# A message-passing kernel whose first stage leaves its common grid of steps: each engine's half turn is written out in an order of its own

## The chip, the cores and the metric

The kernel runs on one core of one Trainium2 chip. A core has TensorE (PE; its weight loads are PEld), VectorE (DVE), ScalarE (ACT), GpSimd (POOL) and SyncE (SP), which here only issues DMAs. The metric is the time of one execution on the device in microseconds; lower is better.

## The reference, cut to what matters

Two graph layers over the same edges, each with a layer norm behind it:

```python
x = _layernorm(x + L0(x, edge_attr_16, edge_attr_4, ...))   # attention over edges, 50000 nodes, 25000 edges
x = _layernorm(x + L1(x, edge_attr_4, edge_attr_8, ...))    # gated convolution over edges
```

L0 normalises the rows of both ends of an edge, projects them to messages, multiplies them by radial weights `rbf @ W_rbf` and the edge's harmonics (a tensor product of scalars and 3-vectors), and gets from that the attention logits (leaky ReLU, then `alpha_dot`) and the values (`sigmoid(val_s)`, `val_v * sigmoid(val_s @ Wg)`), with a second tensor product and an output projection. A softmax over the edges with one destination and a sum by destination follow. For a node without edges L0 gives the node itself, so the first stage computes for every node both norms and L1's self part (`s @ Wsc_s`, `v @ Wsc_v`, SiLU, gates), and later stages overwrite the nodes that have edges.

## The kernel before, in words

Three stages follow one another. Only the first one is touched. It handles 50 edge groups of 512 edges (`TG` = 4 tiles of 128) and 100 node groups of 512 nodes, in 25 turns of a loop; a turn `i` has two edge groups (`u` = 0, 1) and four node groups (`n` = 0 to 3). Buffers exist twice, by `u` or by `n % 2`. An edge group `u` has PSUM banks 3u to 3u+2, the node groups share banks 6 and 7. All data is float32.

The engines run freely and meet only at semaphores: each operation adds to one when it is done, and `wait_ge` of its reader waits for it (`new`: this group's; `wait_old`: the one that last used the same buffer). `new_node` and `wait_old_node` do so for node groups. What an engine does is strictly its program order. That order comes from one helper, `interleaved` (line 87), the same for all five: a turn has 20 places; an edge group's 13 steps stand at every second place, the second group 9 places behind the first; a node group has 13 steps at successive places, 5 places behind the one before. A step beyond place 20 falls into the next turn. Each engine defines `step(i, u, k)` and `node_step(i, n, j)` and does at a place whatever it has there.

The work of an edge group, in the order of its dependences, with the tiles by which the profile names it:
- POOL gathers the rows of both ends (`xg`, L502; four issues for the source, four for the destination). SP stores the destination rows (`xd_rows`), loads indices, `rbf_rep`/`y_rep` and four broadcasts `ybc`.
- DVE sums and centres (`sums` L713, `z` L718) and forms `r`; ACT squares (`sq_s`, `sq_v`); DVE reduces (`ssq`); POOL takes the root (`rstd`); DVE scales (`z` L735, L738).
- PE transposes `z`; ACT copies out `zs`, `zvs`, `zvd`; PE forms messages; ACT copies out `msgs`, `msgv`; PE forms radial weights from `r`, one bank at a time; DVE multiplies (`p_s`, `p_vs`, `p_next`, `p_prev`, `p_vv0`, all L706).
- PE forms logits and values from them; ACT copies out `lv` and takes a Sigmoid (`m_s`); DVE applies the slope (`lv` L753), `valv` and `m_s`; PE forms the gate; ACT takes a Sigmoid (`gate`) and copies four rows; DVE adds, gates and multiplies (`valv`, `m_vs` to `m_prev`).
- PE forms the output (L582 to L589, 4 + 16 matmuls of 128 rows); ACT copies its scalars (`h_sb` L651); DVE forms `uy` and adds it into `h_sb`, which frees the banks; ACT issues the store of `h_sb`.

A node group: SP loads `xn`; DVE takes statistics (L788 to L798); POOL the root `r`; DVE `shift` (L802); ACT scales into `x1n` and stores it; PE transposes it; ACT copies out `Ts`, `Tv`; PE multiplies (L609, L610); ACT takes SiLU (`gates` L679); DVE gates (`gv`), adds (`un`), takes statistics (L811 to L830); POOL the root; DVE `shift` (L833); ACT scales into `outn` and stores it.

Sigmoid and Silu lie in different tables of ACT, so a table load is put in where one follows the other; Copy, Identity and Square cause none between them.

Of the kernel before, what the change touches and what calls it, by code (L numbers as in the profile page):

```python
# [10 lines left out]
P = 128  # L11
# [4 lines left out]
TG = 4  # L16
# [70 lines left out]
def interleaved(eng, iters, edge_step, node_step):  # L87

    def turn(i, first=False, last=False):
        for place in range(20):
            for back in (1, 0):
                if (first and back) or (last and not back):
                    continue
                at = place + 20 * back
                for u in range(2):
                    if (at - 9 * u) % 2 == 0 and 0 <= at - 9 * u < 26:
                        edge_step(i - back, u, (at - 9 * u) // 2)  # L100
                for n in range(NODE_GROUPS):
                    if 0 <= at - 5 * n < 13:
                        node_step(i - back, n, at - 5 * n)

    turn(0, first=True)
    with eng.Fori(1, iters) as i:
        turn(i)
    turn(iters, last=True)


# [29 lines left out]
def build(nc, x, given, records, edge_ids, dst_grid, next_grid, before_mask, weights, vectors, ident, head_mask, out):  # L140
# [14 lines left out]
    with ExitStack() as top:  # L155
# [219 lines left out]
        with ExitStack() as ctx:  # L375
# [15 lines left out]
            primed = sem("primed")  # L391

# [7 lines left out]
            with nc.Block() as block:  # L400
# [34 lines left out]
                def _(sp):  # L435
# [12 lines left out]
                    def step(i, u, k):  # L448
                        if k == 2:
                            sp.wait_ge(x_in[u], 128 * i + 128)  # L450
                            sp.dma_start(xd_rows[bass.ds(2 * i + u, 1)].rearrange("a p f -> (a p) f"),
                                         xg[u][:, TG:2 * TG, :].rearrange(flat)).then_inc(xd_out[u], 16)
                            load_idx(i + 1, u)
                            sp.wait_ge(s0["r_ready"], new(i, u))
                            load_rbf(i + 1, u)
                            cols = bass.ds(i * CHUNK + u * GROUP, GROUP)
                            wait_old(sp, s0["prod_sb"], i, u)
                            for n, (row, rows, rep) in enumerate(((Y0, 1, 128), (YX, 3, 32), (YX + 1, 3, 32), (YX + 2, 3, 32))):
                                sp.dma_start(ybc[u][0:rows * rep, n, :],
                                             edge_rows[row:row + rows, cols].unsqueeze(0).broadcast_to([rep, rows, GROUP])  # L460
                                             ).then_inc(y_in[u], 16)
                        if k == 11:
                            sp.wait_ge(s0["a_sb"], new(i, u))
                            sp.dma_start(a_rows[:, bass.ds(i * CHUNK + u * GROUP, GROUP)], gate[u][96:100, :]).then_inc(a_out[u], 16)

                    def node_step(i, n, j):
                        u, turns = n % 2, 2 * i + n // 2
                        if j == 0:
                            wait_old_node(sp, sn["x1_ready"], i, n)
                            sp.dma_start(xn[u][:].rearrange(flat), node_rows(x, i, n)).then_inc(xn_in[u], 16)  # L470
# [13 lines left out]
                    interleaved(sp, ITERS, step, node_step)  # L484
# [9 lines left out]
                def _(pool):  # L494
# [11 lines left out]
                    def step(i, u, k):  # L506
                        if k == 1:
                            pool.wait_ge(s0["ssq_ok"], new(i, u))
                            pool.tensor_tensor(rstd[u][:].rearrange("p k n -> p (k n)"), ssq[u][:].rearrange("p k n -> p (k n)"), half[:],  # L509
                                               ALU.pow).then_inc(s0["rstd_ok"], 1)  # L510
                        if k == 3:
                            pool.wait_ge(s0["z_ready"], new(i, u))
                            gather(i + 1, u, (0,))
                        if k == 4:
                            pool.wait_ge(xd_out[u], 16 * i + 16)
                            pool.sem_inc(go, 1)
                            gather(i + 1, u, (1,))

                    def node_step(i, n, j):
                        u, turns = n % 2, 2 * i + n // 2  # L520
                        if j == 2:
                            pool.wait_ge(sn["x1_q"], new_node(i, n))
                            pool.tensor_tensor(r1[u][:], q1[u][:], half[:, 0:TG], ALU.pow).then_inc(sn["x1_rstd"], 1)
                        if j == 10:
                            pool.wait_ge(sn["u_q"], new_node(i, n))
                            pool.tensor_tensor(r2_[u][:], q2[u][:], half[:, 0:TG], ALU.pow).then_inc(sn["u_rstd"], 1)  # L526
# [4 lines left out]
                    interleaved(pool, ITERS, step, node_step)  # L531
# [4 lines left out]
                def _(pe):  # L536
# [8 lines left out]
                    def step(i, u, k):  # L545
                        if k == 3:
                            pe.wait_ge(s0["z_ready"], new(i, u))
                            wait_old(pe, s0["hs_sb"], i, u)
                            wait_old(pe, s0["hv_sb"], i, u)
                            for bank, c, n, done in ((0, 0, 128, "zT_s"), (1, 128, 96, "zT_vs"), (2, 224, 96, "zT_vd")):  # L550
                                if bank == 2:
                                    wait_old(pe, s0["gate_sb"], i, u)
                                    wait_old(pe, s0["a_sb"], i, u)
                                pe.sem_inc(go, 1)
                                for t in range(TG):
                                    last = pe.transpose(E(u, bank)[0:n, t * P:(t + 1) * P], z[u][:, t, c:c + n], id_sb[:])
                                last.then_inc(s0[done], 1)
                        if k == 4:
                            job(i, u, 0, ["zs_sb"], [(W("msg_s"), zs[u][:])], "msgs_ps")
                            job(i, u, 1, ["zvs_sb", "zvd_sb"],  # L560
                                [(W("msg_v_src"), zvs[u][:]), (W("msg_v_dst"), zvd[u][:])], "msgv_ps")
                            job(i, u, 2, ["r_ready"], [(W("rbf_s"), r80[u][:])], "w_s")
                        if k == 5:
                            job(i, u, 0, ["msgs_sb"], [(W("rbf_vs"), r80[u][:])], "w_vs")
                        if k == 6:
                            job(i, u, 1, ["msgv_sb"], [(W("rbf_vv1_next"), r80[u][:])], "w_next")
                            job(i, u, 2, ["p_s"], [(W("rbf_vv1_prev"), r80[u][:])], "w_prev")
                            job(i, u, 0, ["p_vs"], [(W("rbf_vv0"), r80[u][:])], "w_vv0")
                        if k == 8:
                            job(i, u, 2, ["p_prev", "p_vv0"], [(W("av_s"), p_s[u][:]), (W("av_dotv"), p_vv0[u][:])], "av_ps")  # L570
                            job(i, u, 1, ["p_next"], [(W("val_v_sv"), p_s[u][:])], "svy_ps")
                        if k == 9:
                            job(i, u, 0, [], [(W("val_v_vs"), p_vs[u][:]), (W("val_v_next"), p_next[u][:]),
                                              (W("val_v_prev"), p_prev[u][:])], "valv_ps")
                            job(i, u, 2, ["lv_sb", "sig_sb"], [(W("gate_a"), lv[u][:])], "gate_ps")
                        if k == 11:
                            pe.wait_ge(s0["ms_sb"], new(i, u))
                            pe.wait_ge(s0["svy_sb"], new(i, u))
                            pe.wait_ge(s0["valv_sum"], new(i, u))
                            o = out_tiles(u)  # L580
                            for t in range(TG):
                                pe.matmul(o[:, t, 96:192], m_s[u][:, t * P:(t + 1) * P], W("out_s"), start=(t % 2 == 0), stop=False,  # L582
                                          skip_group_check=True)
                            pe.wait_ge(s0["prod_sb"], new(i, u))
                            for t in range(TG):
                                e = slice(t * P, (t + 1) * P)
                                pe.matmul(o[:, t, 96:OUT0], m_dot[u][:, e], W("out_dotv"), start=False, stop=False, skip_group_check=True)
# [5 lines left out]
                    def node_step(i, n, j):  # L593
                        u, turns = n % 2, 2 * i + n // 2
                        if j == 6:
                            pe.wait_ge(sn["x1_ready"], new_node(i, n))
                            wait_old_node(pe, sn["gv_ready"], i, n, back=1)
                            for bank, c, width, done in ((6, 0, P, "T_s"), (7, CS, 96, "T_v")):
                                pe.sem_inc(go, 1)
                                for t in range(TG):  # L600
                                    last = pe.transpose(psum[bank][0:width, t * P:(t + 1) * P], x1n[u][:, t, c:c + width], id_sb[:])
# [1009 lines left out]
```

## Time and profile before

| | |
|---|---|
| median of 3 executions | 3269.19 us (3266.0 to 3271.73) |
| profiled execution, time and span | 3266.72 us, 3264.9 us |
| mean granted TensorE clock | 0.828 |
| busy PE / DVE / ACT / POOL | 2622.7 / 2095.3 / 1497.9 / 1488.7 us |
| instructions PE / DVE / ACT / POOL | 13118 / 6509 / 3212 / 1382 |
| DMA | 412.18 MB, 126 GB/s mean |

A share of busy time over the whole span mixes three stages. The first stage fills the first half. The granted clock is a share of full speed: 1.0 is 2.4 GHz, 0.5 is 1.2 GHz.

### The profile page before, as it was taken

The page shows a single profiled execution, that of the slowest core. Times are in us where ns is not written, and L with a number is a line of the kernel's source. Part 1 is how long each engine was busy: PE and PEld are TensorE (multiplying, and loading weights), DVE is VectorE, ACT ScalarE, POOL GpSimd, SP SyncE. Part 2 cuts the span into 40 slices and gives each one's busy share as a digit, 9 for nine tenths or more (in the row PEclk, how much of TensorE's full clock was granted, in tenths as well). Part 3 has the DMA queues.
Part 4 walks back from the last instruction along what each step waited for, and adds up shares of the span by engine and source line. Part 5 has one row for each costly group of instructions (what it writes and reads, how often), then busy time and mean ns, then how long its engine had stood idle before and what let it go on. Part 6 is the DMA issues. An engine that isn't in the chain of part 4 may idle for free. (4 is left out here: it accounts for less than half of the span.)

```text
span 3264.9 us, 51793 instructions
## 1 busy us (share of the span) xinstructions
PE 2622.7 (80%) x13118; PEld 1916.0 (59%) x13118; DVE 2095.3 (64%) x6509; ACT 1497.9 (46%) x3212; POOL 1488.7 (46%) x1382
## 2 busy tenths in 40 slices
PE   1878878887887888888836777777749999999996
PEld 1546545555554655555525666666637777777774
DVE  2777877777777787787745444444426666666664
ACT  1655665665665566566513222222214444444442
POOL 3544544554454454455303333333335555555554
PEclk9888998998898899899856555555569999999998
DMA  5444544444454454445513333333234444444443
GB/s 171 134 141 129 155 133 140 147 147 136 137 156 133 134 159 135 132 146 151 115 46 113 102 111 108 111 112 113 98 88 118 123 127 129 130 130 131 131 131 67
DMA packets 263809, 412.18 MB, mean 126 GB/s; under 512 B 90418, under 2 KB 106456, under 8 KB 263554
## 3 DMA queue, kind: packets, MB, share of 16 engines
q1 hardware_dynamic: 171298, 239.85, 25.2%
q0 software_dynamic: 49280, 73.66, 9.5%
q10 hardware_dynamic: 43200, 98.32, 7.7%
q8 instruction: 11, 0.18, 0.0%
q14 instruction: 20, 0.16, 0.0%
HBM read 274.14 MB, written 152.10 MB: 131 GB/s over the span
## 5 line engine op out<-in xcount | busy, mean ns | idle before, releaser
L542 PE MATMUL banks<-r,w_sb 80*96 80x512 f32 (+1 forms) x500 | 289.7, 700 | 202.2 <-DVE p_s L706 200.2
L526 POOL TENSOR_TENSOR r<-q,half 128x4 f32<-128x4 f32 x100 | 113.4, 1134 | 551.2 <-DVE q L830 550.6
L1007 POOL DMA_INDIRECT x<-x1d,tidx x200 | 197.3, 986 | 312.2 <-ACT x1d L1077 264.5
L542 PEld LDWEIGHTS banks<-r,w_sb 80*96 80x96 f32 (+1 forms) x500 | 89.1, 191 | 352.5 <-DVE p_s L706 244.7
L502 POOL DMA_INDIRECT xg<-in_x,sidx x208 | 208.5, 1002 | 152.5 <-DVE z L738 58.4
L1136 DVE SCALAR_TENSOR_TENSOR uu<-xd,banks 128x320 f32<-128x320 f32 x100 | 44.2, 484 | 318.1 <-PE banks L1053 318.1
L1244 POOL DMA_INDIRECT xg<-x,sidx x208 | 204.4, 982 | 71.6 <-issue 60.6
L502 POOL DMA_INDIRECT xg<-in_x,didx x208 | 204.6, 984 | 57.7 <-issue 57.7
L1260 POOL DMA_INDIRECT out_rows<-od,tidx x200 | 198.8, 994 | 66.1 <-issue 66.1
L1035 PE MATMUL banks<-agg,sel 128*128 128x164 f32 x400 | 162.3, 508 | 79.7 <-ACT agg L1065 79.2
L1065 ACT ACTIVATE agg<-banks 128x164 f32<-128x164 f32 x200 | 61.5, 308 | 341.0 <-PE banks L1035 311.8
L1376 ACT ACTIVATE agg<-banks 128x192 f32<-128x192 f32 x200 | 66.8, 334 | 307.8 <-PE banks L1333 307.8
L664 ACT ACTIVATE x1n<-xn,shift,r 128x160 f32<-128x160 f32 x400 | 175.1, 511 | 67.5 <-DVE shift L802 66.5
L509 POOL TENSOR_TENSOR rstd<-ssq,half 128x16 f32<-128x16 f32 x50 | 145.0, 2900 | 100.2 <-DVE ssq L730 100.1
L1278 PE MATMUL banks<-hid,w_sb 128*128 128x512 f32 (+1 forms) x400 | 187.8, 592 | 0.0
L687 ACT ACTIVATE outn<-un,shift,r 128x160 f32<-128x160 f32 x400 | 175.1, 511 | 18.9 <-DVE shift L833 18.3
L1035 PEld LDWEIGHTS banks<-agg,sel 128*128 128x128 f32 x400 | 108.0, 315 | 113.1 <-ACT agg L1065 113.1
L609 PE MATMUL banks<-w_sb,Ts 128*128 128x96 f32 x800 | 160.9, 284 | 7.1 <-ACT Tv L674 7.1
L1254 POOL TENSOR_TENSOR r<-q,half 128x4 f32<-128x4 f32 x50 | 54.9, 1098 | 244.3 <-DVE q L1462 244.3
L610 PE MATMUL banks<-w_sb,Tv 96*128 96x96 f32 x800 | 161.6, 285 | 0.0
L609 PEld LDWEIGHTS banks<-w_sb,Ts 128*128 128x128 f32 x800 | 130.8, 201 | 52.1 <-ACT Ts L672 35.4
L1033 PE MATMUL banks<-e,sel 128*128 128x164 f32 x400 | 149.8, 477 | 13.2 <-DVE sel L1117 13.2
(233 smaller groups left out, 7794.6 us busy)
## 6 DMA issues: line engine op xcount, KB each, us to landing
ybc<-edge_rows SPq DMA_DIRECT2D x250, 192.0 KB, 4.5
ybc<-edge_rows SPq DMA_DIRECT2D x150, 256.0 KB, 4.0
xn<-in_x SPq DMA_DIRECT2D x100, 320.0 KB, 3.8
x<-x1n ACTq DMA_DIRECT2D x100, 320.0 KB, 3.1
out_rows<-outn ACTq DMA_DIRECT2D x100, 320.0 KB, 2.8
dline<-dst_line SPq DMA_DIRECT2D x100, 256.0 KB, 3.6
xd_rows<-xg SPq DMA_DIRECT2D x50, 320.0 KB, 2.2
h_rows<-h_sb ACTq DMA_DIRECT2D x50, 320.0 KB, 2.3
```

Of the source, the lines that this page charges most:

```text
L502: pool.indirect_dma_start(out=xg[u][:, side * TG + t, :], out_offset=None, in_=x, in_offset=bass.IndirectOffsetOnAxis(ap=idx[:, t:t + 1], ...
L542: last = pe.matmul(E(u, bank)[0:w.shape[1], 0:GROUP], w, rhs, start=(n == 0), stop=(n == len(mms) - 1))
L609: pe.matmul(o[:, 0:96], Ts[u][:, e], W("self_s"), start=True, stop=False, skip_group_check=True)
L610: last = pe.matmul(o[:, 96:192], Tv[u][:, e], W("self_v"), start=False, stop=True, skip_group_check=True)
L664: last = nc.scalar.activation(x1n[u][:, t, :], xn[u][:, t, :], ACT.Identity, scale=r1[u][:, t:t + 1], bias=shift1[u][:, t:t + 1])
L687: last = nc.scalar.activation(outn[u][:, t, :], un[u][:, t, :], ACT.Identity, scale=r2_[u][:, t:t + 1], bias=shift2[u][:, t:t + 1])
L1007: pool.indirect_dma_start(out=x1, in_=x1d[u][:, t, :], in_offset=None, out_offset=bass.IndirectOffsetOnAxis(ap=tidx[u][:, t:t + 1], axis=0 ...
L1033: pe.matmul(o, sel[u][:, 0, t, :], e[u][:, t, :], start=True, stop=False)
L1035: pe.matmul(o, sel[u][:, 1, t, :], prev, start=False, stop=True).then_inc(s3["agg_ps"], 1)
L1244: pool.indirect_dma_start(out=xg[u][:, t, :], out_offset=None, in_=x1, in_offset=bass.IndirectOffsetOnAxis(ap=sidx[u][:, t:t + 1], axis=0) ...
L1260: pool.indirect_dma_start(out=out, in_=od[u][:, t, :], in_offset=None, out_offset=bass.IndirectOffsetOnAxis(ap=tidx[u][:, t:t + 1], axis=0 ...
L1278: pe.matmul(B(u, bank)[0:w.shape[1], 0:GROUP], w, rhs, start=True, stop=True).then_inc(s4[done], 1)
```

## The change

`interleaved` goes. In its place `halves` runs each engine through half turns: in the half turn `(i, u)` one edge group starts. The steps become functions with names, and each engine has a `period` that lists them in its own order. An edge group has four phases: in the half turn in which it starts it is in NORM, in the next in MESSAGE, then ATTEND, then CLOSE; `at(MESSAGE, f)` calls `f` for the group that started one half turn ago. Two node groups start in each half turn; `node(NORM, f, m)` calls `f` for node group `m` (0 or 1) of that pair, and they are passed one by one, so that an engine deals with node 0 and node 1 at different points. Turns 0 to 2 and 25 to 26 are written out, turns 3 to 24 are the loop.

The arithmetic of each operation and its buffers stay. Besides the order: SP's and some other queues get a `sem_inc(go, 1)` after a wait; SP's step 2 is split into `keep_x`, `next_rbf`, `load_y`; `scale_x1` on ACT also waits for `u_ready` of the node group that last used `x1n`. The bodies that are left out below are the old ones with a new name.

```diff
-def interleaved(eng, iters, edge_step, node_step):
-    def turn(i, first=False, last=False):
...
+def halves(eng, iters, behind, half):
+    late = (behind + 1) // 2
+
+    def turn(i):
+        for u in range(2):
+            half(i, u)
+
+    for i in range(late + 1):
+        turn(i)
+    with eng.Fori(late + 1, iters) as i:
+        turn(i)
+    for i in range(iters, iters + late):
+        turn(i)
+
+
+def in_turn(i, u):
+    def at(behind, part, *more):
+        v = u - behind
+        if not isinstance(i, int) or 0 <= i + v // 2 < ITERS:
+            part(i + v // 2, v % 2, *more)
+    return at
+
+
+def node_in_turn(i, u):
+    at = in_turn(i, u)
+
+    def node(behind, part, m):
+        at(behind, lambda i, u: part(i, 2 * u + m))
+    return node
...
+            NORM, MESSAGE, ATTEND, CLOSE = range(4)
...
                 @block.sync
+                    def period(i, u):
+                        at, node = in_turn(i, u), node_in_turn(i, u)
+                        node(NORM, load_nodes, 0)
+                        at(MESSAGE, load_y)
+                        at(NORM, keep_x)
+                        at(NORM, next_rbf)
+                        node(NORM, load_nodes, 1)
+                        at(ATTEND, store_logits)
...
-                    interleaved(sp, ITERS, step, node_step)
+                    halves(sp, ITERS, 3, period)
...
                 @block.gpsimd
+                    def period(i, u):
+                        at, node = in_turn(i, u), node_in_turn(i, u)
+                        node(ATTEND, root_u, 1)
+                        node(MESSAGE, root_x1, 1)
+                        at(MESSAGE, gather_src)
+                        node(NORM, root_x1, 0)
+                        at(NORM, root)
+                        node(MESSAGE, root_u, 0)
+                        at(MESSAGE, gather_dst)
...
                 @block.tensor
+                    def period(i, u):
+                        at, node = in_turn(i, u), node_in_turn(i, u)
+                        at(ATTEND, attend)
+                        node(MESSAGE, node_transpose, 0)
+                        at(MESSAGE, transpose)
+                        at(ATTEND, value)
+                        node(MESSAGE, node_product, 0)
+                        at(MESSAGE, message)
+                        at(ATTEND, gate_product)
+                        node(MESSAGE, node_transpose, 1)
+                        at(MESSAGE, radial)
+                        node(MESSAGE, node_product, 1)
+                        at(MESSAGE, radial_dot)
+                        at(ATTEND, output)
...
                 @block.scalar
+                    def scale_x1(i, n):
+                        u, turns = n % 2, 2 * i + n // 2
+                        act.wait_ge(sn["x1_shift"], new_node(i, n))
+                        wait_old_node(act, sn["u_ready"], i, n)
+                        act.wait_ge(x1_out[u], 16 * turns + 16)
...
+                    def period(i, u):
+                        at, node = in_turn(i, u), node_in_turn(i, u)
+                        at(CLOSE, store)
+                        at(ATTEND, attended)
+                        node(MESSAGE, node_turned, 0)
+                        at(MESSAGE, turned)
+                        at(NORM, squares)
+                        node(MESSAGE, scale_x1, 1)
+                        node(MESSAGE, node_gates, 0)
+                        at(MESSAGE, messages)
+                        node(MESSAGE, store_x1, 1)
+                        at(ATTEND, gates_out)
+                        node(MESSAGE, node_turned, 1)
+                        node(ATTEND, scale_out, 1)
+                        node(NORM, scale_x1, 0)
+                        node(NORM, store_x1, 0)
+                        node(MESSAGE, node_gates, 1)
+                        node(MESSAGE, scale_out, 0)
+                        at(ATTEND, scalars_out)
...
                 @block.vector
+                    def period(i, u):
+                        at, node = in_turn(i, u), node_in_turn(i, u)
+                        at(CLOSE, add_outer)
+                        at(NORM, norm_start)
+                        at(ATTEND, attended)
+                        node(MESSAGE, node_shift, 1)
+                        node(ATTEND, out_shift, 1)
+                        node(NORM, node_norm, 0)
+                        at(NORM, norm_squares)
+                        node(MESSAGE, node_sum, 0)
+                        at(MESSAGE, products)
+                        node(NORM, node_shift, 0)
+                        at(ATTEND, gated)
+                        node(MESSAGE, out_shift, 0)
+                        at(MESSAGE, product_next)
+                        at(NORM, norm_end)
+                        at(MESSAGE, products_left)
+                        node(MESSAGE, node_sum, 1)
+                        node(NORM, node_norm, 1)
```

What the names stand for on ACT and DVE: `store` is the issue of `h_rows`; `attended` is `lv` with the Sigmoid `m_s` on ACT, and `lv`, `valv`, `m_s` (L753 to L760) on DVE; `turned` is `zs`, `zvs`, `zvd`; `messages` is `msgs`, `msgv`; `gates_out` is `gate`; `scalars_out` is `h_sb` L651; `node_turned` is `Ts`, `Tv`; `node_gates` is the Silu `gates`; `scale_x1` and `scale_out` are `x1n` and `outn`. On DVE `norm_start` is L713 to L725, `norm_squares` L729 and L730, `norm_end` L735 and L738, `products` `p_s` and `p_vs`, `product_next` `p_next`, `products_left` `p_prev` and `p_vv0`, `gated` L764 to L770, `add_outer` L775 and L780, `node_norm` L788 to L798, `node_sum` L811 to L830, the shifts L802 and L833. On POOL `root` is `rstd`, `root_x1` and `root_u` are the two `r`.

## Rows read from the trace of the kernel before

**Rows 1.** busy times by stretch: the first stage, one turn, one long turn
```profile
core 0: us, PE busy (x) PEld busy (x) DVE busy (x) ACT busy (x) POOL busy (x), PEclk, DMA share, GB/s
51.30:1660.00 1608.70, 1339.70 (x6500) 878.23 (x6500) 1204.14 (x3600) 961.59 (x1901) 770.20 (x657) 0.89 0.46 139
...
869.23:931.14 61.91, 51.80 (x260) 33.43 (x260) 48.08 (x145) 38.37 (x76) 30.87 (x26) 0.91 0.48 144
1054.41:1121.81 67.40, 57.65 (x260) 39.37 (x260) 48.46 (x146) 38.47 (x76) 30.36 (x26) 0.83 0.44 133
```

**Rows 2.** view of one line, DVE's `sums`: durations min/median/max, first and last start
```profile
L713 DVE TENSOR_REDUCE sums<-xg x50: 670/682/687, 51.3 to 1592.3; 128x8 f32<-128x512 f32 x50
```

**Rows 3.** waits, 300 to 1500 us; total us, times, longest
```profile
PE banks L542 <- DVE p_s L706: 153.7, 19, 8.1
...
DVE uy L775 <- ACT h_sb L651: 108.9, 19, 8.8
```

**Rows 4.** PE's timeline, two turns; start, length, instruction, wait
```profile
871.96 3.73 PE L542 MATMUL banks<-r,w_sb 80*96 80x512 f32 x4 [8.09 <-DVE p_s L706]
...
898.51 1.03 PE L582 MATMUL banks<-w_sb,m_s 128*128 128x96 f32 x8
...
902.95 1.04 PE L601 MATMUL banks<-id_sb,x1n 128*128 128x128 f32 x8
...
1062.37 1.86 PE L582 MATMUL banks<-w_sb,m_s 128*128 128x96 f32 x8
```

**Rows 5.** ACT's table loads by line, 130 to 1560 us; busy us, mean ns
```profile
L641 ACT ACT_TABLE_LOAD x46 | 59.0, 1283 | 0.8
L679 ACT ACT_TABLE_LOAD x46 | 59.0, 1283 | 0.8
```

**Rows 6.** timeline of DVE, the turn from 860 us
```profile
892.33 0.68 DVE L764 TENSOR_TENSOR valv<-valv,banks 96x512 f32<-96x512 f32 x1
...
896.24 0.67 DVE L713 TENSOR_REDUCE sums<-xg 128x8 f32<-128x512 f32 x1
...
904.19 0.69 DVE L706 TENSOR_TENSOR p_s<-msgs,banks 128x512 f32<-128x512 f32 x1
...
907.18 0.56 DVE L775 TENSOR_TENSOR uy<-banks,y_all 128x384 f32<-128x384 f32 x1
907.78 0.56 DVE L780 TENSOR_TENSOR h_sb<-banks,uy 128x384 f32<-128x384 f32 x1
...
911.59 0.61 DVE L811 TENSOR_TENSOR gv<-gates,banks 128x192 f32<-128x192 f32 x2
...
914.61 0.17 DVE L830 TENSOR_SCALAR q<-mv 128x4 f32<-128x4 f32 x1
```

**Rows 7.** timeline of ACT, the same turn
```profile
887.17 0.58 ACT L622 ACTIVATE lv<-banks 128x512 f32<-128x512 f32 x1
887.76 1.28 ACT L641 ACT_TABLE_LOAD   x1
...
892.08 0.62 ACT L646 ACTIVATE gate<-banks 96x512 f32<-96x512 f32 x1
...
895.12 0.34 ACTq L691 DMA_DIRECT2D out_rows<-outn  x1
...
897.61 1.28 ACT L679 ACT_TABLE_LOAD   x1
898.90 0.55 ACT L679 ACTIVATE gates<-banks 128x192 f32<-128x192 f32 x2
899.34 0.63 ACT L629 ACTIVATE sq_s<-z 128x512 f32<-128x512 f32 x1
...
900.60 1.75 ACT L664 ACTIVATE x1n<-xn,shift,r 128x160 f32<-128x160 f32 x4
```

**Rows 8.** DMA issues of the page: KB each, median us to landing
```profile
xn<-in_x SPq DMA_DIRECT2D x100, 320.0 KB, 3.8
```

**Rows 9.** timeline of DVE, first turn
```profile
63.26 0.95 DVE L738 TENSOR_TENSOR z<-xg,rstd 128x768 f32<-128x768 f32 x1
```

More of the change, by code:

```diff
@@ L84, in staggered, with wait_before @@
         turn(i)
-def interleaved(eng, iters, edge_step, node_step):
-    def turn(i, first=False, last=False):
[L93 to L106, printed above, removed]
-        turn(i)
-    turn(iters, last=True)
+def halves(eng, iters, behind, half):
[4 more added lines that the diff above has]
+    for i in range(late + 1):
+        turn(i)
+    with eng.Fori(late + 1, iters) as i:
[13 more added lines that the diff above has]
+    return node
+def wait_before(eng, sem, i, u):
+    eng.wait_ge(sem, 2 * i + u + 1)
 def new(i, u):
@@ L519, in node_step, with root @@
-                    def node_step(i, n, j):
-                        u, turns = n % 2, 2 * i + n // 2
[L521 to L526, printed above, removed]
+                    def root(i, u):
+                        pool.wait_ge(s0["ssq_ok"], new(i, u))
+                        pool.tensor_tensor(rstd[u][:].rearrange("p k n -> p (k n)"), ssq[u][:].rearrange("p k n -> p (k n)"), half[:],
+                                           ALU.pow).then_inc(s0["rstd_ok"], 1)
@@ L543, in job @@
                         last.then_inc(s0[done], 1)
[L545 to L580, printed above, removed]
-                            for t in range(TG):
-                                pe.matmul(o[:, t, 96:192], m_s[u][:, t * P:(t + 1) * P], W("out_s"), start=(t % 2 == 0), stop=False,
-                                          skip_group_check=True)
-                            pe.wait_ge(s0["prod_sb"], new(i, u))
-                            for t in range(TG):
-                                e = slice(t * P, (t + 1) * P)
-                                pe.matmul(o[:, t, 96:OUT0], m_dot[u][:, e], W("out_dotv"), start=False, stop=False, skip_group_check=True)
-                                for m, w in ((m_vs, "out_vs"), (m_next, "out_next"), (m_prev, "out_prev")):
-                                    last = pe.matmul(o[:, t, 0:96], m[u][:, e], W(w), start=False,
-                                                     stop=(t % 2 == 1 and w == "out_prev"), skip_group_check=True)
-                            last.then_inc(s0["h_ps"], 1)
@@ new lines, in node_transpose @@
+                    def node_transpose(i, n):
+                        u, turns = n % 2, 2 * i + n // 2
+                        pe.wait_ge(sn["x1_ready"], new_node(i, n))
+                        wait_old_node(pe, sn["gv_ready"], i, n, back=1)
+                        for bank, c, width, done in ((6, 0, P, "T_s"), (7, CS, 96, "T_v")):
+                            pe.sem_inc(go, 1)
+                            for t in range(TG):
+                                last = pe.transpose(psum[bank][0:width, t * P:(t + 1) * P], x1n[u][:, t, c:c + width], id_sb[:])
+                            last.then_inc(sn[done], 1)
@@ new lines, in squares @@
+                    def squares(i, u):
+                        act.wait_ge(s0["xc_ok"], new(i, u))
+                        if not (isinstance(i, int) and i == 0 and u == 0):
+                            act.wait_ge(s0["ssq_ok"], 2 * i + u + 1)
+                        nc.scalar.activation(sq_s[:, :, :, 0:CS], z[u][:, :, 0:2 * CS].rearrange("p t (s c) -> p t s c", s=2), ACT.Square, scale=CS ** -0.5)
+                        nc.scalar.activation(sq_v[:, :, 0:CV3], xg[u][:, :, CS:D], ACT.Square, scale=CV ** -0.5).then_inc(s0["sq_ok"], 1)
@@ new lines, in attended, with gates_out @@
+                    def attended(i, u):
+                        evict(i, u, "av_ps", "gate_ps", lv, 2, 128, "av_sb")
+                        wait_old(act, s0["h_ps"], i, u)
+                        nc.scalar.activation(m_s[u][64:128, :], E(u, 2)[64:128, :], ACT.Sigmoid).then_inc(s0["sig_sb"], 1)
+                    def gates_out(i, u):
+                        act.wait_ge(s0["gate_ps"], new(i, u))
+                        wait_old(act, s0["valv_sb"], i, u)
+                        act.wait_ge(a_out[u], 16 * i + 16)
+                        nc.scalar.activation(gate[u][0:96, :], E(u, 2)[0:96, :], ACT.Sigmoid).then_inc(s0["gate_sb"], 1)
+                        nc.scalar.activation(gate[u][96:100, :], E(u, 2)[96:100, :], ACT.Copy).then_inc(s0["a_sb"], 1)
@@ new lines, in scalars_out, with store @@
+                    def scalars_out(i, u):
+                        act.wait_ge(s0["h_ps"], new(i, u))
+                        act.wait_ge(h_out[u], 16 * i + 16)
+                        nc.scalar.activation(h_sb[u][:, :, 0:CS], out_tiles(u)[:, :, 96:OUT0], ACT.Copy).then_inc(s0["hs_sb"], 1)
+                    def store(i, u):
+                        act.wait_ge(s0["hs_sb"], new(i, u))
+                        act.wait_ge(s0["hv_sb"], new(i, u))
+                        act.dma_start(h_rows[bass.ds(2 * i + u, 1)].rearrange("a p f -> (a p) f"),
+                                      h_sb[u][:].rearrange(flat)).then_inc(h_out[u], 16)
@@ new lines, in node_gates @@
+                    def node_gates(i, n):
+                        u, turns = n % 2, 2 * i + n // 2
+                        act.wait_ge(sn["o_ps"], new_node(i, n))
+                        wait_old_node(act, sn["u_ready"], i, n)
+                        for m in range(2):
+                            last = nc.scalar.activation(
+                                gates[u][:, 2 * m:2 * m + 2, :],
+                                psum[6 + m][:, 0:2 * MSG].rearrange("p (t f) -> p t f", t=2)[:, :, 0:96], ACT.Silu)
+                        last.then_inc(sn["gates_sb"], 1)
```

489 lines of the change are left out of this document (250 added, 239 removed).

## The prediction

> **What bounds the kernel now.** Only the first stage changes, so I first ask how long it is and whether one engine fills it. The busy times by stretch [rows 1] put it between the first `sums` (51.3 us) and 1660 us: 1608.7 us of a span of 3264.9. In it PE is busy for 1339.7 us, DVE 1204.1, ACT 961.6, POOL 770.2, so no engine fills it. One turn of the loop (two edge groups, four node groups) takes 61.91 us, with 51.80 of PE and 48.08 of DVE; one turn in four takes 67.40 at a lower granted clock (0.83 against 0.91) [rows 1]. `sums` runs 50 times, from 51.3 to 1592.3 us [rows 2], so 49 steps take 1541 us: about 31.5 us for one edge group, which I call a half turn.
>
> Who waits for whom says why [rows 3]. Over 19 turns PE waits 153.7 us for `p_s`, 8.1 us at a time, and DVE waits 108.9 us for ACT's `h_sb`. They take turns: DVE has `gated`, `node_sum` and a new group's `sums` in front of `p_s` while PE stands at its radial product; then PE has the output product in front of everything while DVE stands at `h_sb`. The cause is the order in the queues, not missing capacity. The pause also costs clock: the radial product after it takes 3.73 us for four matmuls, and in the long turn the eight `m_s` matmuls take 1.86 us where they otherwise take 1.03 [rows 4].
>
> **The floors.** Half a turn of work is 24.0 us of DVE and 25.9 of PE, 19.2 of ACT, 15.4 of POOL (halves of [rows 1]). Behind the pause some 6 us of PE work run at about half speed [rows 4], which costs some 3 us a turn; at the high level PE's half is about 24.2. DVE's own waits inside a block (an aggregate for its statistics) bring it to about 25. Nothing is removed from DVE, PE or POOL. So the gain lies between 31.5 and 25 us, and the new orders decide where.
>
> **What ACT gains in work.** Today ACT loads a table twice per group, once for Sigmoid and once for Silu: 46 each in 46 groups [rows 5], because both sigmoids follow each other or come without a Silu between. The new order is Sigmoid (`attended`), Silu (`node_gates` 0), Sigmoid (`gates_out`), Silu (`node_gates` 1): four loads per half turn, two more, each 1.28 us. ACT rises to about 21.9 us busy. It stays below DVE, but two of the four loads lie in the chain below.
>
> **The chain.** I set zero at the start of `add_outer` on DVE and follow one half turn. Costs are start to start, taken where the engine was not kept waiting.
> - DVE `add_outer`: `h_sb` is done 1.16 us after `uy` starts (907.18 to 907.78 + 0.56) [rows 6].
> - ACT's queue begins with `store`, which waits for exactly that. All of ACT's half turn is queued behind it. I take 0.1 for a release between engines, an estimate (`h_sb` starts 0.04 after `uy` has ended, on one engine [rows 6]); the DMA issue itself takes 0.34 [rows 7], and 0.1 passes until the next activation. So `lv` starts at 1.7.
> - `attended`, `node_turned` 0 and `turned` stand together in the old trace too, from `lv` at 887.17 to `gate` at 892.08, with one table load: 4.91 [rows 7]. That gives 6.6.
> - `squares` (899.34 to 900.60) and `scale_x1` (1.75) take 3.0 [rows 7]: 9.6. Table load and two `gates` activations, 897.61 to 898.90 + 0.55: 1.84 [rows 7]. `gates_sb` comes at 11.5.
> - DVE meanwhile needs 7.0 us for its blocks up to `node_norm` 0 (its 25.05 less the 16.45 below and 1.6 of `norm_squares`, two reductions), waits 1.0 for `sq_v` (8.0), does `norm_squares`, and at 9.6 stands at `node_sum` 0, which needs those gates: it waits 1.9, until 11.55.
> - From there DVE has `node_sum` twice, `products`, `gated`, `product_next`, `norm_end`, `products_left`, `node_norm` 1 and two shifts. In the old trace the stretch from `p_s` at 904.19 to the end of `node_sum` (914.61 + 0.08) is 10.50 and holds all of them but one `node_sum` and `gated`, and `add_outer` besides (1.16 at most, 1.1 if the next block overlaps its end). So 10.50 - 1.1 + 3.10 (911.59 to 914.69) + 3.91 (892.33 to 896.24) = 16.4 [rows 6].
>
> 11.55 + 16.45 = **28.0 us per half turn**, and then `add_outer` of the next one starts. The loop is closed: DVE waits 2.9 us in it, ACT waits for `store`.
>
> **What lies beside it.** PE: output product 4.44 us (898.51 to 902.95) [rows 4], of which 3.6 follow `prod_sb` at 19.9, so `h_ps` is there at 23.5 and ACT's `scalars_out`, last in its queue, at about 24.9: 3 us before `add_outer` wants it. The 8.1 us wait is gone, since `p_s` and `p_vs` stand ahead of `gated` on DVE. PE's waits become small: about 2 us at `transpose` (whose banks `add_outer` frees at 1.2), 0.7 at `node_transpose` 1 (which `node_sum` 0 frees at 12.2), 0.5 each at `w_prev` and `output`; 3.7 us in all of 28.0. None is as long as the pauses after which rows 4 show the low clock, so I count the high level (2.4 GHz) throughout. POOL: `gather_dst` is behind `root_u` 0 and ends near 22, the rows land at about 26 if they take the 3.8 us of `xn` [rows 8], and `norm_start` wants them at 29.1. SP: `load_nodes` 1 moves behind `next_rbf` and waits for `scale_x1` 1 at 9.6; its 320 KB are there by 14 for a use at 26. `load_y`, four issues, is queued ahead of `keep_x` but waits for a `prod_sb` of the half turn before. The added wait of `scale_x1` (for `u_ready`) looks back one pair and is 10 us old: nothing. The added `sem_inc` instructions: nothing by the rows (SP has idle time), at most 0.1 us each on a queue that nobody waits for.
>
> **The table load, weighed.** The load after `lv` starts at 887.76, at the very end of `lv` (887.17 + 0.58) [rows 7]: a switch costs 1.3 us with the overlap that it breaks. The Trainium skill (ScalarE: Activation LUTs, "What ACT_TABLE_LOAD costs") adds a drain of 1.38 us to the 1.28. By that page the two switches in the chain would cost 2.8 us more, 30.8 instead of 28.0; the stretch of 4.91 us holds one whole switch and leaves no room for it.
>
> **The sum.** 47 half turns are full. Before: 1608.7 - 47 x 31.5 = 128 us for the ends. After: the first half turn until 66.9 us (15.6: the first `z` ended at 64.2 [rows 9], plus 1.0 for a root that now stands ahead and 1.7 for `node_norm`), the second 19 (DVE without attend and gate), the third 27, then 23 without a new group, and 17 for the last group's attend, output and outer sum: 102 us. So 47 x 3.5 + 26 = 190 us. The profiled execution took 3266.7 us, its span 3264.9; the median of the runs shown is 2.5 us above it. 3266.7 - 190 + 2 = **3078 us**.
>
> **Rivals.**
> - *A second way round binds.* After the first gates ACT has 10.8 us of queue up to the Silu of node 1 (messages, two switches, `node_turned`, `scale_out`, `scale_x1`, each DMA wait), so `gates_sb` comes at 22.3 and DVE's second `node_sum` wants it at 23.2. The margin is only 0.9 us; small waits of ACT for PE beyond it lengthen the period one for one. For it: six of those blocks wait for another engine. Against: each input is done over 1 us ahead. Period 29 to 31, 3125 to 3220, middle 3172. Chance 0.17.
> - *The store does not hold ACT.* If the chain is shorter than I make it, DVE's work is all: 25 us, 47 x 3.0 less, 2937; half way, 3010. Against it: the store's wait is first in the queue. Chance 0.12.
> - *PE falls to the low clock in the pauses of 2 us.* Then it is slower. The long turn shows the price: PE is busy 57.65 us in it against 51.80 [rows 1], 5.9 more, on top of the 3 that the short one loses: 9 us. On 24.2 of work with 2 of pause the half turn is 35 us, 47 x 7 more: 3407. It decides from 32 us per half turn on, where the gain is used up. For it: one turn in four already loses the clock for long. Against: that follows an 8 us pause. Chance 0.05. The Trainium skill (TensorE: Matmul & The Clock Gate, "A second HAM failure mode: psum-queue depth-cycling") states that frequent short idles between groups make the clock swing between its levels; by that page this case would be likelier. In the turn of 61.91 us the mean clock is 0.91 with the 8 us pause in it [rows 1].
> - *Each switch drains as the page says*, 30.8 us, 47 x 2.8 more: 3210. The rows speak against it. Chance 0.02.
> - *The order changes nothing*: a pause like the old one comes back elsewhere, 31.5 us, about 3240 to 3267. Chance 0.03.
>
> **Numbers.** The forecast (period 27.3 to 28.8, 3045 to 3116) has 0.61. Eight in ten lie in 3005 to 3175: half of the shorter case and half of the longer one. A measurement of this kernel tells about 0.2%, 6.5 us. Faster 0.93, within 0.02, slower 0.05.
>
> **What would show it.** `sums` every 28.0 us; `uy` no longer waiting for ACT `h_sb`; instead DVE waits about 1.0 us at `ssq` for `sq_v` and 1.9 at `gv` for `gates`, each half turn; ACT idle some 4 us ahead of `lv`, released by DVE `h_sb`; 200 table loads; PE's longest wait about 2 us, at `z`; granted clock near 1.0 in the stage; nothing new after it. Wrong if ACT does not wait at `lv`, if the clock falls, or if the second `gv` of a half turn waits for `gates`.

## The result, and the profile after

The changed kernel takes 3110.69 us (median of 4, 3103.84 to 3115.08), the kernel before 3269.18. The ratio is 0.951, 95% interval 0.949 to 0.953: 158 us less. The forecast was 3078 us in a range of 3005 to 3175.

The profiled execution took 3103.84 us, its span is 3102.0. Busy times by stretch for the first stage, the rest, and three pieces of one half turn (columns as in [rows 1]; the share before the DMA's is the granted clock):

```profile
51.30:1502.30 1451.00, 1283.27 (x6500) 827.85 (x6500) 1206.69 (x3600) 1077.48 (x1999) 785.32 (x657) 0.97 0.49 154
1502.30:3102.00 1599.70, 1277.92 (x6614) 1033.10 (x6614) 889.45 (x2882) 535.59 (x1311) 710.92 (x712) 0.77 0.38 113
...
860.00:862.00 2.00, 0.66 (x6) 0.69 (x7) 1.83 (x4) 0.25 (x1) 1.82 (x2) 1.00 0.15 37
862.00:864.00 2.00, 2.00 (x9) 1.57 (x8) 2.00 (x5) 1.97 (x3) 1.70 (x2) 0.50 0.63 205
864.00:866.00 2.00, 2.00 (x4) 0.73 (x3) 1.94 (x8) 1.98 (x5) 1.57 (x2) 0.65 0.53 142
```

The stage ends at 1502.3 instead of 1660 us and holds the same work: PE is busy for 1283 of 1451 us, against 1340 of 1609 [rows 1]. Of the 162.9 us by which the profiled executions differ it gives 157.7; the other 5.2 lie in the later stages, which the change does not touch (1599.7 us against 1604.9). DVE's `sums`, as in [rows 2]:

```profile
L816 DVE TENSOR_REDUCE sums<-xg x50: 674/674/686, 51.6 to 1434.0; 128x8 f32<-128x512 f32 x50
```

49 steps take 1382.4 us. The full half turns soon alternate between 28.51 and 28.79 us. Waits from 300 to 1300 us, the view of [rows 3] (total, times, longest):

```profile
ACT lv L693 <- DVE h_sb L892: 173.2, 35, 5.4
...
DVE gv L926 <- ACT gates L762: 48.8, 25, 2.0
...
PE banks L603 <- issue: 47.0, 18, 2.6
...
PE banks L603 <- DVE h_sb L892: 38.7, 17, 2.3
DVE ssq L833 <- ACT sq_v L700: 37.6, 35, 1.2
...
PE banks L590 <- DVE p_s L811: 7.9, 19, 0.5
```

Neither pair of [rows 3] is left: PE waits 0.5 us at most for `p_s`, and DVE's `uy` does not wait for `h_sb`. In their place ACT waits for DVE's `h_sb` (173.2 us in 35 half turns), DVE for the gates and for `sq_v`. PE stands still once in each half turn, for up to 2.6 us, at the transposes (L603). One half turn on DVE (start, length, instruction, wait):

```profile
859.84 0.56 DVE L887 TENSOR_TENSOR uy<-banks,y_all 128x384 f32<-128x384 f32 x1
860.53 0.56 DVE L892 TENSOR_TENSOR h_sb<-banks,uy 128x384 f32<-128x384 f32 x1
...
868.08 0.69 DVE L833 TENSOR_REDUCE ssq<-sq_s 128x8 f32<-128x520 f32 x1 [0.96 <-ACT sq_v L700]
...
871.64 0.62 DVE L926 TENSOR_TENSOR gv<-gates,banks 128x192 f32<-128x192 f32 x2 [1.99 <-ACT gates L762]
...
883.32 0.60 DVE L926 TENSOR_TENSOR gv<-gates,banks 128x192 f32<-128x192 f32 x2
...
888.62 0.56 DVE L887 TENSOR_TENSOR uy<-banks,y_all 128x384 f32<-128x384 f32 x1 [0.44 <-issue]
```

And on ACT:

```profile
861.30 0.34 ACTq L731 DMA_DIRECT2D h_rows<-h_sb  x1
861.75 0.60 ACT L693 ACTIVATE lv<-banks 128x512 f32<-128x512 f32 x1 [4.67 <-DVE h_sb L892]
862.36 1.28 ACT L714 ACT_TABLE_LOAD   x1
863.66 0.59 ACT L714 ACTIVATE m_s<-banks 64x512 f32<-64x512 f32 x1
...
869.70 1.28 ACT L762 ACT_TABLE_LOAD   x1
871.00 0.55 ACT L762 ACTIVATE gates<-banks 128x192 f32<-128x192 f32 x2
...
882.14 0.55 ACT L762 ACTIVATE gates<-banks 128x192 f32<-128x192 f32 x2
```

From `uy` at 859.84 one can follow the forecast's chain: `h_sb` is done at 861.09, ACT issues the store at 861.30, `lv` starts at 861.75 after a wait of 4.67 us, the first gates end at 871.55, and DVE, which has waited 1.99 us, starts `gv` at 871.64. It then works without a wait of more than 0.2 us to the end of its queue and reaches the next `uy` at 888.62. The second gates end at 882.69, 0.63 us before DVE wants them.

### The profile page after: what moved, and what is told of

It is laid out like the page before. It is cut to its first block and busy times, and to the rows that moved or that the text cites. A ratio compares the mean times of both kernels' runs of the same rounds, so it can differ in the third digit from the quotient of the medians.

```text
span 3102.0 us, 52050 instructions
## 1 busy us (share of the span) xinstructions
PE 2562.0 (83%) x13118; PEld 1861.5 (60%) x13118; DVE 2100.2 (68%) x6509; ACT 1613.1 (52%) x3310; POOL 1505.2 (49%) x1382
## 5 line engine op out<-in xcount | busy, mean ns | idle before, releaser
L564 POOL TENSOR_TENSOR r<-q,half 128x4 f32<-128x4 f32 x100 | 102.3, 1023 | 393.3 <-DVE q L945 393.3
L538 POOL DMA_INDIRECT xg<-in_x,sidx x208 | 237.2, 1140 | 100.9 <-issue 61.4
L590 PE MATMUL banks<-r,w_sb 80*96 80x512 f32 (+1 forms) x500 | 249.4, 600 | 12.5 <-DVE p_s L811 11.8
L603 PE MATMUL banks<-id_sb,z 128*96 128x128 f32 (+1 forms) x600 | 94.9, 320 | 116.0 <-DVE h_sb L892 58.3
L1391 POOL TENSOR_TENSOR r<-q,half 128x4 f32<-128x4 f32 x50 | 54.9, 1099 | 243.6 <-DVE q L1599 243.6
L655 PEld LDWEIGHTS banks<-id_sb,x1n 128*128 128x128 f32 (+1 forms) x800 | 90.9, 135 | 126.5 <-issue 126.1
```

Source lines behind the costliest of these rows:

```text
L538: pool.indirect_dma_start(out=xg[u][:, side * TG + t, :], out_offset=None, in_=x, in_offset=bass.IndirectOffsetOnAxis(ap=idx[:, t:t + 1], ...
L590: last = pe.matmul(E(u, bank)[0:w.shape[1], 0:GROUP], w, rhs, start=(n == 0), stop=(n == len(mms) - 1))
```

## The experiments

All edits are to the changed kernel, where nothing else is said, and only reorder calls in a `period`. Each median is of four executions; the kernel before, in the same series, had 3266 to 3267.

**The old grid with one pair moved.** In the kernel before, on DVE:

```diff
-                        if k == 6:
+                        if k == 5:
                             product(i, u, msgs, "msgs_sb", 128, 2, "w_s", p_s, "p_s", "svy_ps")
```

(with `p_vs` under the same condition).

> The kernel before, with one edit: DVE forms p_s and p_vs one step (two places of 20) earlier in the grid. If the gain of the change lies in that one misplaced pair, PE's wait of 8.1 us and with it DVE's wait for h_sb of 4.8 us go, and the turn falls from 63.1 to 56 to 58 us: about 3120 to 3150. Rival (the whole hand-made order is needed, another wait takes the place): a turn of 61 us or more, 3220 or more.

3176.5 us, 90 less than before (0.973, 0.970 to 0.977), between the two theories. The wait for `p_s` is gone and two others stand in the trace, 4 and 2.9 us long, in every turn:

```profile
DVE p_vs L706 <- issue: 67.0, 17, 4.0
...
PE banks L601 <- DVE gv L811: 48.6, 17, 2.9
```

A turn is now 57.4 to 60.7 us. One misplaced pair was worth 90 of the change's 158 us. Which of the other changes of order the rest needs, this run does not tell.

**One piece moved into the chain.** On ACT:

```diff
+                        at(MESSAGE, messages)
                         node(MESSAGE, node_gates, 0)
-                        at(MESSAGE, messages)
```

> The changed kernel, with messages ahead of node_gates 0 on ACT: 1.1 us of work put into the chain from h_sb to node 0's gates and taken from behind it. Theory (that chain sets the half turn): one for one, 28.65 to 29.8 us, 47 times 1.1 = 52 us more, about 3163; perhaps 10 more if msgv is not yet there. Rival (another loop sets it, or there is slack): 3110 to 3125.

3218.2 us, 108 more than the changed kernel: twice what was expected. The timeline of ACT:

```profile
870.10 0.69 ACT L693 ACTIVATE msgs<-banks,msg_bias 128x512 f32<-128x512 f32 x1
871.82 0.59 ACT L693 ACTIVATE msgv<-banks 96x512 f32<-96x512 f32 x1 [1.03 <-PE banks L590]
...
872.43 1.28 ACT L762 ACT_TABLE_LOAD   x1
873.73 0.55 ACT L762 ACTIVATE gates<-banks 128x192 f32<-128x192 f32 x2
```

`msgv` waits 1.03 us for PE, whose message product now is the late one. The first gates end at 874.28, that is 13.94 us after this half turn's `uy` (860.34) against 11.71: 2.2 us more. The half turns grew by 2.1 (30.42 and 31.02). So the chain is paid one for one. The size was off by the granted clock: it falls at the transposes in all but one of the half turns from 308 to 1291 us, and PE's messages are late by that. Here is a half turn with the fall, and the one without (columns as in [rows 1]):

```profile
1045.81:1076.83 31.02, 26.29 (x130) 17.34 (x130) 24.20 (x74) 21.70 (x40) 16.26 (x14) 0.94 0.46 144
1230.14:1259.99 29.85, 25.03 (x130) 15.96 (x130) 24.22 (x74) 21.56 (x40) 16.27 (x14) 1.00 0.51 150
```

In the second `msgv` does not wait, and it is 1.1 us longer than the same half turn of the changed kernel (28.78), which is the piece alone. The other 1.2 us come when PE is slow: the piece brought its message product into the path.

**One piece moved out of it.** On ACT:

```diff
-                        node(MESSAGE, scale_x1, 1)
                         node(MESSAGE, node_gates, 0)
+                        node(MESSAGE, scale_x1, 1)
```

> The changed kernel, with node_gates 0 ahead of scale_x1 1 on ACT, 1.75 us of work taken out of the chain to the first gates and put behind them. If the chain to node 0's gates were the only one, the half turn would fall by 1.75 to 26.9, 82 us less, about 3028. My theory has a second loop behind it: node 1's gates end 22.85 us after add_outer starts and DVE wants them at 23.48, so only about 0.6 us can be won before DVE waits at the second gv: half turn 28.0 to 28.3, 20 to 30 us less, about 3085. Rival: nothing, 3110.

3086.1 us, 25 less, with half turns of 28.0 to 28.5 us. DVE still waits for gates, now 53 times in 35 half turns instead of once in each, so at the second `gv` too:

```profile
DVE gv L926 <- ACT gates L762: 32.5, 53, 1.1
```

**Both gates earlier.** The same, and:

```diff
+                        node(MESSAGE, node_gates, 1)
                         node(NORM, scale_x1, 0)
                         node(NORM, store_x1, 0)
-                        node(MESSAGE, node_gates, 1)
```

> The changed kernel with both loops shortened on ACT: node_gates 0 ahead of scale_x1 1 (as in the run that gave 3086), and node_gates 1 ahead of scale_x1 0 and its store. Theory: that run won only 0.5 us of 1.75 because node 1's gates came late; with those 2.2 us earlier the first chain is free to fall by its whole 1.75: half turn 26.9, 80 us less than 3110, about 3030. Rival (something else than node 1's gates held that run, such as PE behind its pause at the transposes): no better than 3075.

3033.8 us, 77 less than the changed kernel; half turns of 26.88 and 27.16. The second loop was what had held most of the edit before. DVE's waits for gates are down to 0.3 us, and what it still waits for in each half turn is `sq_v` (1.2 us at most). PE's pause at the transposes is down too, to 1.0 and 1.2 us, and the clock stays at 1.00; in the run before, half turns in which it fell were 0.1 to 0.4 us longer, so a small part of this gain can be the clock's.

**No table loads.** On ACT (`gate` in the same way):

```diff
-                        nc.scalar.activation(m_s[u][64:128, :], E(u, 2)[64:128, :], ACT.Sigmoid).then_inc(s0["sig_sb"], 1)
+                        nc.scalar.activation(m_s[u][64:128, :], E(u, 2)[64:128, :], ACT.Silu).then_inc(s0["sig_sb"], 1)
```

> The changed kernel, with Silu in place of both Sigmoids of the first stage (its results differ by that), so that ACT loads no table there. Theory: two of the four loads of a half turn lie in the chain from h_sb to node 0's gates, 1.3 us each, so the half turn falls from 28.65 by 2.6 to about 26.0, 122 us less, some 2988; of the other two loads nothing is seen. Rival 1 (the four loads count in full, ACT is the bound): 5.2 us less per half turn, limited by DVE's 25.5: 2960. Rival 2 (ACT's loads are hidden): nothing, 3110.

3049.7 us, 61 less, half of what was expected for two loads in the chain. Half turns are 26.1 to 28.4 us; DVE waits less for gates (22.1 us) and newly for PE at `p_vs` (38.9 us). From 286 us on the half turns of 27.6 us and more are those in which the transposes take over 2 us, and those of 26.1 to 26.7 us the ones in which they take 1.5. The next run shows why.

**The store out of the head of ACT's queue.**

```diff
-                        at(CLOSE, store)
                         at(ATTEND, attended)
                         node(MESSAGE, node_turned, 0)
                         at(MESSAGE, turned)
+                        at(CLOSE, store)
```

> The changed kernel, with ACT's store issued behind turned instead of at the head of its half turn, so that lv no longer waits for DVE's h_sb. Theory (ACT held by the store, then DVE held by node 0's gates, sets the 28.65 us half turn): the loop is cut, the gates of node 0 are done near 9 us after add_outer starts instead of 11.8, DVE waits nowhere for long and its own work of about 25.5 us sets the half turn: 25.5 to 26.3 us, about 125 us less, some 2985. ACT's wait for h_sb disappears. Rival (DVE and PE hold each other, or the gathers do): the wait moves, half turn 28 us or more, 3080 or more.

3049.8 us, 61 less: the loop is cut (ACT no longer waits for `h_sb` at all), but only half of the gain arrives. Half turns of 26.7 and of 28.45 us mix. PE's timeline at `transpose`, a bad half turn and a good one:

```profile
804.07 2.76 PE L603 MATMUL banks<-id_sb,z 128*128 128x128 f32 x12 [2.39 <-issue]
...
832.67 1.50 PE L603 MATMUL banks<-id_sb,z 128*128 128x128 f32 x12 [2.14 <-DVE h_sb L892]
```

and DVE's in the first of them, with the `sums` that begin it and the next:

```profile
803.89 0.68 DVE L816 TENSOR_REDUCE sums<-xg 128x8 f32<-128x512 f32 x1
...
817.74 0.68 DVE L811 TENSOR_TENSOR p_vs<-msgv,banks 96x512 f32<-96x512 f32 x1 [1.09 <-PE banks L590]
...
832.34 0.67 DVE L816 TENSOR_REDUCE sums<-xg 128x8 f32<-128x512 f32 x1
```

PE stands still for 2.1 to 2.4 us at `transpose` in both. After the first pause the same 12 transposes take 2.76 us instead of 1.50: the granted clock in that stretch is 0.53 to 0.61, elsewhere 1.00. The messages come late, and DVE waits 1.09 us at `p_vs`. The granted clock of these two half turns:

```profile
803.89:832.34 28.45, 26.07 (x130) 17.30 (x130) 24.11 (x74) 21.96 (x40) 14.84 (x13) 0.94 0.50 157
832.34:859.03 26.69, 24.16 (x130) 16.13 (x130) 24.02 (x73) 22.13 (x41) 16.68 (x14) 1.00 0.52 167
```

From 202 to 1379 us 16 half turns take 28.3 to 28.5 us, and the clock falls to 0.50 at the transposes of each of them and of no other. With ACT out of the way PE's dips are in the path.

**The pause filled.** The run before, and on PE `value` ahead of `transpose`:

```diff
-                        at(MESSAGE, transpose)
                         at(ATTEND, value)
+                        at(MESSAGE, transpose)
```

> The run with store behind turned (3050) with one more edit: on PE value stands ahead of transpose, so that PE has 2.6 us of work where it paused 2.1 to 2.4 us for DVE's h_sb. Theory: in that run the granted clock fell to 0.5 for some 3.5 us after many of those pauses and the half turns of 28.45 us (against 26.7) are those; without the pause the clock stays at 1.0, all half turns take 26.7 or less, down to DVE's 25.5: 2985 to 3015. Rival (ACT's late gates hold DVE, not PE): 3045 to 3050 as before.

2991.2 us, 59 less than the run before it; half turns of 25.94 and 26.27, with no slow one among them. Busy times from 300 to 1350 us, clock 1.00:

```profile
300.00:1350.00 1050.00, 993.22 (x5226) 640.81 (x5225) 965.14 (x2903) 880.49 (x1607) 623.87 (x523) 1.00 0.56 171
```

**That PE edit alone,** with `store` at the head of ACT's queue as in the changed kernel. The diff is the one above.

> The changed kernel with that PE edit alone: value ahead of transpose. Theory: in the changed kernel PE's pause at the transposes and the dips of the clock after it lie beside the chain through store and node 0's gates, so the clock rises to nearly 1.0 in the stage and the time stays: 3100 to 3112. Rival (the pause and the dips are the part by which the half turn is longer than the 28.0 us that the sum gave): 28.0 us, about 3080.

3165.4 us, 55 *more* than the changed kernel. My theory failed here. Waits and busy times of this run:

```profile
PE banks L665 <- ACT Tv L755: 96.4, 50, 2.9
...
DVE p_vs L811 <- PE banks L590: 31.1, 23, 1.5
```

```profile
300.00:1350.00 1050.00, 946.64 (x4560) 622.16 (x4560) 849.26 (x2532) 760.30 (x1407) 549.24 (x458) 0.91 0.48 150
```

With the store at the head of ACT's queue, `Tv` comes late, and `value` had been the work that covered that wait. Moved forward, it closes the pause at the transposes and opens one of up to 2.9 us at `node_product` 0. The clock in the stage is 0.91 instead of 0.97, and the products behind the pause are late for ACT and DVE (1.5 us at `p_vs`). Two half turns of the common kind, and two of the few in which the clock falls less:

```profile
718.88:779.87 60.99, 55.32 (x261) 35.97 (x260) 48.42 (x145) 43.38 (x80) 31.79 (x26) 0.89 0.47 147
987.87:1045.66 57.79, 51.12 (x261) 33.06 (x260) 48.38 (x145) 43.13 (x80) 31.23 (x27) 0.97 0.52 155
```

The second pair is only 0.5 us longer than a turn of the changed kernel (57.3). So most of the loss comes in the half turns in which the clock is low for longer; the new pause stands at a place behind which other engines wait.

**Everything together.** `store` behind `turned`, `value` ahead of `transpose`, and on ACT both gates early; ACT's queue is then, in its middle:

```diff
                         at(MESSAGE, turned)
+                        at(CLOSE, store)
                         at(NORM, squares)
-                        node(MESSAGE, scale_x1, 1)
                         node(MESSAGE, node_gates, 0)
+                        node(MESSAGE, scale_x1, 1)
...
+                        node(MESSAGE, node_gates, 1)
                         node(NORM, scale_x1, 0)
                         node(NORM, store_x1, 0)
-                        node(MESSAGE, node_gates, 1)
```

> The best run so far (store behind turned, value ahead of transpose: 2991, half turns of 25.94 and 26.27 us) with node_gates 0 ahead of scale_x1 1 and node_gates 1 ahead of scale_x1 0 and its store. In that run DVE still waits 0.65 us per half turn at node 0's gv and otherwise only within its own blocks and 0.44 us at the turn's boundary. Theory (DVE's own work is now the bound): the 0.65 goes, 25.3 to 25.6 us, 25 to 30 us less, about 2965. Rival (moving scale_x1 1 back delays PE's node_transpose 1 and p_s): the gain is eaten, 2985 or more.

2959.7 us, 0.906 of the kernel before (0.903 to 0.910), the lowest median of all. `sums` runs from 51.3 to 1288.9 us, 25.3 us a step; the full half turns take 25.50 and 25.65. From 300 to 1300 us DVE waits for no other engine any more, but in its own blocks and 0.44 us at every second `uy`:

```profile
DVE mv L905 <- DVE st L899: 15.5, 78, 0.2
...
DVE uy L887 <- issue: 8.4, 19, 0.4
```

```profile
300.00:1350.00 1050.00, 1010.08 (x5326) 654.14 (x5325) 974.63 (x2915) 884.92 (x1626) 624.34 (x525) 1.00 0.55 171
```

**No table loads, once more,** the two activations with Silu, now on the run of 2991 us.

> The same best run (2991) with Silu in place of both Sigmoids of the first stage (results differ by that), so without its table loads. With store at the head that edit won 60 us. Theory (ACT is no longer in the loop, DVE is): at most the 0.65 us of DVE's wait at gv, so 2960 to 2991. Rival (ACT's 5.2 us of loads still count): 2930 or less.

2963.1 us: 28 less, the 0.65 us wait at `gv` and no more. ACT is busy for 204 us less than with both gates early and the loads, and the time is the same within the spread of either (2948 to 2971):

```profile
300.00:1350.00 1050.00, 1011.20 (x5325) 657.20 (x5325) 974.44 (x2915) 680.90 (x1461) 625.87 (x525) 1.00 0.57 171
```

## Why the prediction came out as it did

- *What bounds the kernel.* Right: not an engine but the queues' order. The two waits named went, and the run on the old grid shows that the place of `p_s` and `p_vs` was 90 of the 158 us.
- *Four table loads.* Right. In 44 half turns of the changed kernel ACT has 89 loads for the gates and 89 for the sigmoids, where [rows 5] has one of each per group:

```profile
L762 ACT ACT_TABLE_LOAD x89 | 114.2, 1283 | 28.2 <-ACT x1n L740 27.4
L720 ACT ACT_TABLE_LOAD x45 | 57.7, 1283 | 5.4 <-PE banks L590 4.8
L714 ACT ACT_TABLE_LOAD x44 | 56.5, 1283 | 0.8
```

  `lv` ends at 862.35, the load starts at 862.36 and ends at 863.64, `m_s` starts at 863.66. The Trainium skill's drain of 1.38 us beside the load (ScalarE: Activation LUTs, "What ACT_TABLE_LOAD costs") is not in these rows.
- *The chain.* Its members and their order are as forecast, and moving pieces in and out moved the time. Its length was 28.65 instead of 28.0. The half turn shown above is 28.78 long: 0.2 more than forecast lie before `lv` (1.91), 0.05 between `lv` and `gv` (9.89), 0.1 in DVE's queue behind it (16.54 against 16.45), and 0.44 at its end, ahead of `uy`, where the profile shows no releaser. The other kind is 28.51. The half turns of the other variants alternate too, by 0.15 to 0.6 us where the clock does not change; it would fit the loop's branch once a turn, which was not tried.
- *The step that was mis-sized* is this term of the sum. The 46 steps from 117.8 to 1434.0 us are 28.6 us each, and 47 x 0.6 = 29 us; the ends gave 4 more (the first full `sums` at 117.8, where the sum gives 114; 68 us behind the last one against 67). So the stage took 1451.0 us instead of 1418.7. The later stages took 5 less, and the median lies 7 us above the profiled execution, not 2; that these two cancel is chance.
- *PE at the high level throughout.* Wrong, without cost in the changed kernel. The forecast named a falling clock as a sign that it would be wrong, and the sign came. The pause came where it was forecast, 2.2 to 2.6 us long instead of 2, but the clock does fall after it: 0.50 and 0.65 in the two stretches after it above, and the transposes take 2.21 us instead of 1.50:

```profile
861.34 2.21 PE L603 MATMUL banks<-id_sb,z 128*128 128x128 f32 x12 [2.33 <-DVE h_sb L892]
```

  The chain does not pass there: ACT comes to `msgv` at 872.00, when PE has it ready, and half turns with slow transposes and with fast ones are equally long, 28.51 and 28.79 us. That it cost nothing was luck: nothing in the forecast says where slow PE work would be taken up, and in the run with `messages` first it costs 1.2 us in nearly every half turn. The rule of the Trainium skill named in the forecast (TensorE: Matmul & The Clock Gate, "A second HAM failure mode: psum-queue depth-cycling"), that short idles between groups make the clock swing, agrees for the pauses of 2 us and more: the stage's clock is 0.97 with them and 1.00 in the four runs without them, which have shorter ones, up to 1.2 us, in each half turn. My rival's price was worked out wrongly besides: the 9 us of PE time that [rows 1] and [rows 4] give are for a turn, 4.5 for a half turn, and 24.2 + 4.5 + 2 is 30.7 us and not 35, about 3205 us instead of 3407. In the half turn shown the transposes and `value` lose 1.7.
- *The rival of a second way round.* Its margin, forecast as 0.9 us, is 0.63. It did not bind, and binds as soon as the first is shortened.
- *The store does not hold ACT.* Refuted by the wait of 173.2 us and by the run without it.

## What to carry to other kernels

Write the order as a loop and sum it: from one engine's release through the other's queue and back. The period is that sum, and the first instruction of a queue that waits for a late result holds everything behind it; a store that nobody waits for should not stand there. A shortened loop is worth only its distance to the next one, so list the second and third with their margins first. A filler moved into one gap leaves the gap it came from. Before a change of time is put down to a chain, set half turns at the high clock against those in which it falls.

## What the runs showed of the hardware that was not expected

TensorE's granted clock fell from 1.0 to 0.50 (2.4 to 1.2 GHz) after pauses of 2.1 to 2.6 us, though not after each of them, and was back at 1.0 within the same half turn. In the kernel before it fell within the pause of 8 us, in which PE stands from 863.9 to 871.96 us:

```profile
866.00:868.00 2.00, 0.00 (x0) 0.00 (x0) 1.97 (x7) 0.97 (x3) 0.00 (x0) 0.82 0.06 2
868.00:870.00 2.00, 0.00 (x0) 0.00 (x0) 1.77 (x10) 0.00 (x0) 0.63 (x1) 0.50 0.00 0
```

In the four runs whose longest pauses on PE are 0.6 to 1.2 us from 300 to 1300 us (both gates earlier, the pause filled, and the two runs after those) the clock there reads 1.00.
